# A GRU decoder's step: the new state by a scan over four terms with subtraction, the candidate gate second, and TensorE's loop boundary behind the state product

### What does this kernel compute?

```python
def _L1_xcond_ref(dec_seq, enc_hiddens, last_hidden, W_att, V_att, Wi, Uh, b):
    ...
    def step(h, x_t):
        hid = jnp.broadcast_to(h[:, None, :], (Bn, Sn, Hn))
        combined = jnp.concatenate([hid, enc_hiddens], axis=2)
        score = jnp.tanh(jnp.einsum('bsk,kh->bsh', combined, W_att))
        score = jnp.einsum('bsh,h->bs', score, V_att[:, 0])
        attn = jax.nn.softmax(score, axis=-1)
        context = jnp.einsum('bs,bsh->bh', attn, enc_hiddens)
        inp = jnp.concatenate([x_t, context], axis=1)
        gz, gr, gh = jnp.split(inp @ Wi + b, 3, axis=1)
        rz, rr, rh = jnp.split(h @ Uh, 3, axis=1)
        z = jax.nn.sigmoid(gz + rz)
        r = jax.nn.sigmoid(gr + rr)
        hh = jnp.tanh(gh + r * rh)
        h_new = z * h + (1.0 - z) * hh
        return (h_new, h_new)
    _, outs = jax.lax.scan(step, last_hidden, jnp.swapaxes(dec_seq, 0, 1))
```

### Which lines change?

The state was formed by a scan over three terms (the candidate's tanh, -h/2 from GpSimd, and the old state) with the factors 0, 1 and the share tz - 1, which a VectorE instruction of its own computed. Now the scan has four terms with the factors 0, -1, tz and 1, and it subtracts each term after the multiplication: the terms are the tanh, h, h and the tanh again, in a tile of their own. ScalarE writes tz straight into the factors and the candidate's tanh into two places in one instruction, and GpSimd writes the two middle terms in one instruction. The VectorE instruction for the share is gone.

The gate products and their scans come in the order R, N, Z, where they were R, Z, N. On TensorE the state product stands at the end of the half before, so that the loop's boundary lies between it and the two filler products, where it lay between the gate terms and the state product.

```diff
@@ -1050,7 +1050,7 @@
 
 
 
-        MIX = 3
+        MIX = 4
         state = sb("state", [P, GROUPS, PARTS, GB, MIX])
         halves = sb("halves", [P, GB])
         other_batch = sb("other_batch", [P, GB])
@@ -1060,9 +1060,11 @@
         ALL = 4 * PARTS
         steps = sb("steps", [P, GROUPS, GB, ALL])
         mix_steps = sb("mix_steps", [P, GROUPS, GB, MIX])
+        mix_terms = sb("mix_terms", [P, GROUPS, GB, MIX])
+        minus_halves = sb("minus_halves", [P, GB])
         s_select = sem("s_select")
         s_state = [sem(f"s_state{i}") for i in range(PARTS)]
-        s_neg_h = sem("s_neg_h")
+        s_old_h = sem("s_old_h")
         s_kept = sem("s_kept")
 
         def state_parts(g):
@@ -1112,7 +1114,9 @@
 
                 e.memset(steps[:, :, :, 0:1], 0.0)
                 e.memset(steps[:, :, :, PARTS:PARTS + 1], 0.0)
-                e.memset(mix_steps[:, :, :, 1:2], 1.0)
+                e.memset(mix_steps[:, :, :, 1:2], -1.0)
+                e.memset(mix_steps[:, :, :, MIX - 1:MIX], 1.0)
+                e.memset(minus_halves[:, :], -0.5)
                 e.affine_select(out=other_batch[:, :], in_=other_batch[:, :], compare_op=ALU.is_ge, fill=-1e30,
                                 base=0, pattern=[[-BLOCK, GB]], channel_multiplier=1).then_inc(s_select, 1)
                 e.wait_ge(s_select, 2)
@@ -1121,7 +1125,9 @@
                 for g in range(GROUPS):
                     cond = vecT[:, COND + g * GB:COND + (g + 1) * GB]
                     e.tensor_scalar(state[:, g, 0, :, MIX - 1], cond, -2.0, 1.0, ALU.mult, ALU.mult).then_inc(s_state[0], 1)
-                    e.tensor_scalar(state[:, g, 0, :, 1], cond, -1.0, 1.0, ALU.mult, ALU.mult).then_inc(s_neg_h, 1)
+                    for i in (1, 2):
+                        last = e.tensor_scalar(mix_terms[:, g, :, i], cond, 1.0, 1.0, ALU.mult, ALU.mult)
+                    last.then_inc(s_old_h, 1)
                 second_remainder(e, 0)
 
             @block.vector
@@ -1177,7 +1182,6 @@
             s_reset_zero = sem("s_reset_zero")
             s_newarg = sem("s_newarg")
             s_new = sem("s_new")
-            s_share = sem("s_share")
 
 
             hp_ps = [pair[2 + g][:, HALF - GB:HALF] for g in range(GROUPS)]
@@ -1209,26 +1213,26 @@
 
                 def two_steps(t):
                     t1 = value(t + 1)
-                    k = [value(t * GROUPS + n) for n in range(6)]
-                    half((1, t, k[2]), (0, t, k[1]))
-                    half((0, t1, k[3]), (1, t, k[2]))
-                    half((1, t1, k[4]), (0, t1, k[3]))
-                    half((0, value(t + 2), k[5]), (1, t1, k[4]))
+                    k = [value(t * GROUPS + n) for n in range(7)]
+                    half((1, t, k[2]), (0, t, k[1]), (0, k[3]))
+                    half((0, t1, k[3]), (1, t, k[2]), (1, k[4]))
+                    half((1, t1, k[4]), (0, t1, k[3]), (0, k[5]))
+                    half((0, value(t + 2), k[5]), (1, t1, k[4]), (1, k[6]))
 
                 K_END = S * GROUPS
-                half((0, 0, 1), None)
+                half((0, 0, 1), None, (1, 2))
                 with e.Fori(0, S - 2, 2) as t:
                     two_steps(t)
-                half((1, S - 2, K_END - 2), (0, S - 2, K_END - 3))
-                half((0, S - 1, K_END - 1), (1, S - 2, K_END - 2))
-                half((1, S - 1, K_END), (0, S - 1, K_END - 1))
-                half(None, (1, S - 1, K_END))
+                half((1, S - 2, K_END - 2), (0, S - 2, K_END - 3), (0, K_END - 1))
+                half((0, S - 1, K_END - 1), (1, S - 2, K_END - 2), (1, K_END))
+                half((1, S - 1, K_END), (0, S - 1, K_END - 1), None)
+                half(None, (1, S - 1, K_END), None)
 
             block = mem_c.enter_context(nc.Block())
 
             @block.gpsimd
             def _(e):
-                def half(att, upd):
+                def half(att, upd, ahead):
                     if upd is None:
                         return
                     g, t, k = upd
@@ -1236,8 +1240,9 @@
                     e.tensor_tensor(hall[:, g * GB:(g + 1) * GB, bass.ds(t, 1)],
                                     state[:, g, 0, :, MIX - 1:MIX], halves[:, :].rearrange("p (b o) -> p b o", o=1),
                                     ALU.mult).then_inc(s_kept, 1)
-                    e.tensor_tensor(state[:, g, 0, :, 1], state[:, g, 0, :, MIX - 1], halves[:, :],
-                                    ALU.mult).then_inc(s_neg_h, 1)
+                    e.tensor_tensor(mix_terms[:, g, :, 1:3], state[:, g, 0, :, MIX - 1:MIX].broadcast_to([P, GB, 2]),
+                                    minus_halves[:, :].rearrange("p (b o) -> p b o", o=1).broadcast_to([P, GB, 2]),
+                                    ALU.mult).then_inc(s_old_h, 1)
                 all_steps(e, half)
 
             @block.tensor
@@ -1309,34 +1314,36 @@
                         e.matmul(pair[2 + g][:, HALF + P:2 * HALF], ident_bf[:, :], enc_gate[:, i % B, 0, :],
                                  start=True, stop=True)
 
-                def half(att, upd):
-                    if att:
+                def half(att, upd, ahead):
+
+                    if att and upd:
                         g, t, k = att
-                        previous_state(g, k)
-                        if not upd:
-                            e.wait_ge(s_reset_zero, 2 * GROUPS)
-                            idle(g, 10)
-                            e.wait_ge(s_others, GROUPS)
-                        else:
-                            idle(g, 2)
+                        idle(g, 2)
                     if upd:
                         g, t, k = upd
                         prob_total(g, k)
                         gate(R, g)
+                        gate(N, g)
                         gate(Z, g)
-                        gate(N, g)
                     if att:
                         g, t, k = att
                         score(g, k, upd[2] if upd else None)
                         idle(g, 0 if upd else 6)
                         input_terms(g, t)
                         state_terms(g, k)
-
+                    if ahead:
+                        g, k = ahead
+                        previous_state(g, k)
+
+                previous_state(0, 1)
+                e.wait_ge(s_reset_zero, 2 * GROUPS)
+                idle(0, 10)
+                e.wait_ge(s_others, GROUPS)
                 all_steps(e, half)
 
             @block.scalar
             def _(e):
-                def half(att, upd):
+                def half(att, upd, ahead):
                     if att:
                         g, t, k = att
                         e.wait_ge(s_hp_ps, k)
@@ -1351,9 +1358,10 @@
                         e.wait_ge(s_arg[R], k)
                         e.activation(reset[:, g, :, 1], arg[:, g, 0, :, TERMS - 1], ACT.Tanh).then_inc(s_tr, 1)
                         e.wait_ge(s_arg[Z], k)
-                        e.activation(tz[:, g, :], arg[:, g, 1, :, TERMS - 1], ACT.Tanh).then_inc(s_tz, 1)
+                        e.activation(mix_steps[:, g, :, 2], arg[:, g, 1, :, TERMS - 1], ACT.Tanh).then_inc(s_tz, 1)
                         e.wait_ge(s_newarg, k)
-                        e.activation(state[:, g, 0, :, 0], new_arg[:, g, :, 1], ACT.Tanh).then_inc(s_new, 1)
+                        e.activation(mix_terms[:, g, :, ::MIX - 1], new_arg[:, g, :, 1:2].broadcast_to([P, GB, 2]),
+                                     ACT.Tanh).then_inc(s_new, 1)
                     if att:
                         g, t, k = att
                         e.wait_ge(s_scored, k)
@@ -1409,8 +1417,8 @@
                         g, t, k = upd
                         e.wait_ge(s_inv, k)
                         scan_gate(g, R, k)
+                        scan_gate(g, N, k)
                         scan_gate(g, Z, k)
-                        scan_gate(g, N, k)
                         e.wait_ge(s_tr, k)
                         e.wait_ge(s_arg[N], k)
 
@@ -1418,9 +1426,7 @@
                                              reset[:, g, :, :].rearrange("p b n -> p (b n)"),
                                              arg_new[:, g, :, :].rearrange("p b n -> p (b n)")[:, PARTS - 1::TERMS], 0.0,
                                              ALU.mult, ALU.add).then_inc(s_newarg, 1)
-                        e.wait_ge(s_neg_h, k)
-                        e.wait_ge(s_tz, k)
-                        e.tensor_scalar(mix_steps[:, g, :, MIX - 1], tz[:, g, :], 1.0, None, ALU.subtract).then_inc(s_share, 1)
+                        e.wait_ge(s_old_h, k)
                     if att:
                         g, t, k = att
                         e.wait_ge(s_score, k)
@@ -1428,10 +1434,10 @@
                     if upd:
                         g, t, k = upd
                         e.wait_ge(s_new, k)
-                        e.wait_ge(s_share, k)
-                        both = state[:, g, 0, :, :].rearrange("p b n -> p (b n)")
```

(7 more changed lines are left out.)

### Where does the old version spend its time?

The page is one execution under the profiler, slowest core; times in us unless marked ns, Lnnn a source line. Parts: engine busy times, 40 slices in busy tenths (PEclk is TensorE's granted clock), DMA queues, the critical chain, the costliest instruction groups (busy, mean ns, idle before and its releaser), DMA issues. The chain is left out here.

```text
span 1091.7 us, 62318 instructions
## 1 busy us (share of the span) xinstructions
PE 953.2 (87%) x24871; PEld 770.9 (71%) x24872; DVE 809.1 (74%) x4268; ACT 610.3 (56%) x2240; POOL 243.7 (22%) x724
## 2 busy tenths in 40 slices
PE   5776539999369999999999999999999999999972
PEld 3554415555138888888888888888888888888861
DVE  4888553444458888888888888888888888888877
ACT  4343213333126666666666666666666666667640
POOL 3443163666511111111111111111111111111110
PEclk9798569999779999999999999999999999999985
DMA  9700822111100000000000000000000000000000
GB/s 290 249 1 1 96 99 37 35 34 29 50 4 2 0 0 0 0 0 0 0 0 0 0 0 0 0 0 0 0 0 0 0 0 0 0 0 0 0 2 19
DMA packets 31603, 25.88 MB, mean 24 GB/s; under 512 B 10205, under 2 KB 24426, under 8 KB 31322
## 3 DMA queue, kind: packets, MB, share of 16 engines
q1 hardware_dynamic: 30074, 22.49, 8.1%
q0 software_dynamic: 1504, 3.09, 0.9%
HBM read 19.91 MB, written 5.66 MB: 23 GB/s over the span
## 5 line engine op out<-in xcount | busy, mean ns | idle before, releaser
L1284 PE MATMUL pair<-prob,enc_gate 128*128 128x24 bf16 x9216 | 271.9, 183 | 0.0
L1284 PEld LDWEIGHTS pair<-prob,enc_gate 128*128 128x128 bf16 x9216 | 250.7, 96 | 4.1
L1236 POOL TENSOR_TENSOR hall<-state,halves 128x4 f32 (+1 forms) x256 | 52.2, 204 | 648.6 <-DVE state L1433 648.6
L1346 ACT ACTIVATE bent<-enc_pre,hp 128x128 f32<-128x128 f32 x512 | 177.7, 394 | 8.4
L1369 DVE TENSOR_TENSOR prob<-prob 128x16 f32<-128x16 f32 x512 | 89.9, 176 | 70.9 <-ACT prob L1361 62.1
L1309 PE MATMUL pair<-enc_gate,ident_bf 128*128 128x384 bf16 x526 | 126.6, 323 | 0.0
L1302 PEld LDWEIGHTS pair<-V_rows,bent 128*32 128x32 f32 x8192 | 120.9, 111 | 0.0
L1395 DVE TENSOR_TENSOR args<-enc_pre,hp 128x256 f32<-128x256 f32 x256 | 108.9, 426 | 13.4 <-ACT hp L1343 13.0
L1302 PE MATMUL pair<-V_rows,bent 128*32 128x1 f32 x8192 | 115.6, 171 | 0.0
L1293 PE MATMUL pair<-bent,V_rows 128*32 128x128 f32 x2048 | 109.1, 285 | 1.6
L1348 ACT ACTIVATE bent<-args 128x256 f32<-128x256 f32 x256 | 102.4, 400 | 0.1
(11 more groups left out here) (244 smaller groups left out, 1683.1 us busy)
## 6 DMA issues: line engine op xcount, KB each, us to landing
W_sb<-in_L_ffn_W_dram SPq DMA_DIRECT2D x8, 1024.0 KB, 9.4
rows<-slots_in SPq DMA_DIRECT2D x31, 64.5 KB, 1.8
slots_in<-zeros SPq DMA_DIRECT2D x1, 1984.0 KB, 20.4
moe_g<-in_L_ffn_gamma_dram SPq DMA_DIRECT2D x1, 1024.0 KB, 20.0
moe_b<-in_L_ffn_beta_dram SPq DMA_DIRECT2D x1, 1024.0 KB, 13.3
gathered<-y_tok SPq DMA_DIRECT2D x8, 128.0 KB, 2.6
resid<-in_x_dram SPq DMA_DIRECT2D x1, 512.0 KB, 4.5
ctx_tok<-in_ctx_dram SPq DMA_DIRECT2D x1, 512.0 KB, 5.7
```

The source lines that it names most:

```text
L1284: last = e.matmul(gate_copies(c, g), enc_gate[:, g * CHUNKS + q, i, at:at + H], parts.broadcast_to([P, COPIES, PARTS, GB]), start=False, s ...
L1346: e.activation(bent[:, g, j, :], enc_pre[:, g * GB + j, :], ACT.Tanh, bias=hp[:, g, j:j + 1])
```

### How long did it take before?

| | before |
|---|---|
| median of 3 runs | 1093.68 us (1093.43 to 1096.57) |
| profiled execution, its own time | 1093.53 us |
| its span | 1091.7 us |
| PE busy | 953.2 us (87%) |
| DVE busy | 809.1 us (74%) |
| ACT busy | 610.3 us (56%) |
| POOL busy | 243.7 us (22%) |

### What happened to the run time?

Change in run time: -1.0%.

| | before | after |
|---|---|---|
| median | 1094.44 us (1093.43 to 1096.57, 4 runs) | 1083.05 us (1082.35 to 1084.3, 4 runs) |
| ratio, 95% interval | | 0.9895 (0.9876 to 0.9913) |
| span of the profiled execution | 1091.7 us | 1080.9 us |
| DVE busy, instructions | 809.1 us, 4268 | 777.4 us, 4012 |
| PE busy | 953.2 us | 944.7 us |

The kernel became 11.4 us faster. The 256 VectorE instructions that formed the share are gone, and nearly all of the gain lies in the decoder's loop.

What follows compares the result with a forecast made beforehand. It took the decoder to be bound by one 2.78 us cycle per half through TensorE and ScalarE; only the boundary's move counted, 63 x 0.13 = 8 us, so 1093.7 - 8 = 1085.5 us, range 1079 to 1092.

Steps and rivals of the forecast that it cites:

- What bounds the loop: Decoder's steps: one cycle crossing TensorE twice, through ScalarE's last tanh, 2.78 us a half; none of TensorE's idle time from VectorE's state.
- The boundary's price: TensorE's loop boundary, once per four halves, 63 times: 12.8 us idle ahead of the state product, 0.20 us each.
- Where the gap goes: Boundary moved behind the state product: part of the gap hides before the score product, 0.13 us won per trip, 8 us.
- The earlier state: VectorE: candidate second and dropped share bring state and maximum perhaps 0.15 us sooner, into slack, 0 to 0.02 us a half.
- The share: VectorE instruction dropped by the change, counted as 0.17 us on VectorE, its gain falling into slack.
- The fourth term "off the path": The state scan's fourth term, like the doubled writes of ScalarE and GpSimd, was said to lie off the path.

### Why was the prediction right in its time and wrong in its mechanism?

The words used here: a half is the time from one state product (TensorE's product on the new state) to the next; four halves are a trip of the hardware loop; the fillers are two products whose result nobody uses; the lead is the time from the end of the VectorE scan that forms the state to the start of the state product.

**The time.** The forecast was 1085.5 us, 8 us faster, in a range of 1079 to 1092. Measured were 1083.05 us against 1094.44, ratio 0.9895 (0.9876 to 0.9913). That the sum came so close is luck. It credited all of the gain to the boundary's move, 0.13 us a trip, and none to the work on VectorE. In the traces the half with the boundary became 0.24 us shorter, and the other three together 0.07 us longer. The move alone gained 0.02 us a trip.

**What bounds the loop: half right.** The prediction read one cycle of 2.78 us through TensorE and ScalarE and took VectorE to be in slack, since the profile puts none of TensorE's idle time down to the state. There was a second cycle through VectorE, of 2.81 us, hidden behind the boundary's pause: the state product behind each pause came late, and the lead of the next three ran down from 0.11 to 0.09 to 0.06 us. At 0.06 us the product waits for the state: that is its lead in every half once the boundary alone is moved. The idle time in the profile does not show this wait, since by their modelled ends the products ahead still ran; the lead shows it. Once the pause is gone, that cycle binds. With the boundary moved behind the two fillers and VectorE left alone, all four halves took 2.81 us, with a lead of 0.06 us in each.

**The boundary's price: right in kind, a little low.** It was read as 0.20 us of idle time per trip ahead of the state product. The half with it took 3.04 us where the others took 2.78 to 2.79, so 0.25 us, and after the change 2.80.

**Where the gap goes: wrong in the main.** The prediction said that part of it would "hide under the two-pass f32 product and the wait for the probabilities", so that 0.13 us a trip would be won, whatever VectorE did. With the boundary's move alone the kernel took 1091.9 us against 1093.76, hardly a gain: the state product started 0.06 us after the state, and the fillers 0.46 us behind the product where 0.24 are usual. A part did hide ahead of the score product, which waits for the last tanh: it came 0.12 us late where the fillers came 0.21 us late, and the half became 0.09 us shorter than before. The three other halves, now bound by the cycle through VectorE, together grew by 0.07 us and took nearly all of that back.

What hides the rest is the lead. In five kernels in which it lay between 0.05 and 0.20 us, the fillers always started 0.51 to 0.52 us after the state was ready. So the boundary directly behind the state product is passed in a time that counts from the new state, and if the state comes while the array still works through the products ahead, a part of the passage falls into that time. The Trainium skill ("Perfetto Trace Analysis", section Sequencer Loop) tells that a sequencer pushes engine instructions into a queue, where they wait for semaphores, while a control instruction starts to execute in its microcode. Were the wait for the state met in the queue alone, the boundary could be passed before the state was there; the constant 0.52 us speaks against that, and the measurement decides. Whether the sequencer itself stands at this wait was not measured, only inferred. Nor does this explain the boundary ahead of the state product: with it there, all else as after the change, it stood behind 52 short products and its 0.22 us showed in full.

**The earlier state: wrong, and the main miss.** The candidate second and the dropped share were put at 0 to 0.02 us a half, "into slack". They are what makes the move worth something: the lead rose from 0.06 us (boundary moved alone) to 0.20 us, the fillers came 0.32 and not 0.46 us behind the product, and the half with the boundary fell from 2.95 to 2.80 us. With the old gate order in the changed kernel the lead was 0.11 us and the time 1090.54 us against 1093.76. With one more VectorE instruction that delayed only the state by 0.07 us, the change won 7.5 us and not 11.4. With the boundary put back ahead of the state product, the rest of the change made the kernel slower, 1097.56 us against 1093.76.

**The share: wrong in kind.** The share is the VectorE instruction that formed tz - 1. It was counted as 0.17 us of VectorE's time. With the new order it would have been a wait: with the share kept, boundary and order moved, VectorE stood idle for 0.28 us ahead of it, until the tanh of Z was there, with the maximum queued behind, and the kernel took 1113.15 us against 1096.61. The fourth term, which lets ScalarE write the factor itself, is what makes the order usable.

**The fourth term "off the path": wrong, by 4.6 us in the kernel before.** It moves the states from 12 to 16 bytes apart. With rows that wide and nothing else of the change the kernel before took 1098.21 us against 1093.76; TensorE's last state products went from 204 to 223 ns, and the state product started 0.02 us later. After the change they show 224 ns and the halves without a boundary are up to 2.82 us long. What this costs inside the changed kernel was not measured apart.

**The main cause.** The pause of the loop's boundary on TensorE's path, 0.25 us once per trip, is taken off it by moving it behind the state product and by having the state ready 0.20 us before that product. The passage is 0.22 us long (0.52 us from the state to the fillers, where 0.30 are usual with a lead of 0.06 us). Of it 0.12 us now hide in the lead, and 0.10 us ahead of the score product. The half with the boundary fell from 3.04 to 2.80 us and a trip from 11.39 to 11.22 us, and 63 trips make 10.6 of the 11.4 us. The same can be had another way: with the boundary behind the fillers and VectorE unchanged, the kernel took 1087.54 us against 1096.61, ratio 0.9913 (0.9895 to 0.9931), an interval that overlaps that of the change. Whether both together would give more was not run.

### What carries over to other kernels?

Where the boundary of a hardware loop stands in an engine's order decides what it costs. Directly behind a wait that is met just in time it showed, behind two long products that wait for nothing it did not, and behind 52 short ones it showed in full. So try the places, long instructions that wait for nothing first, or have the awaited value ready earlier. An engine that looks slack in a loop with a pause may be next in line once the pause is gone: look at how its lead changes from one half to the next, not at its mean and not at the idle time alone. When the order on one engine changes, check each instruction that stands in line on another for an input that has become late.

### What did the runs show of the hardware?

- With TensorE's loop boundary behind one product that waits for the state, the next product started 0.51 to 0.52 us after the state was ready, in five kernels in which the lead varied from 0.05 to 0.20 us. Behind two fillers of 384 columns, the boundary left nothing to see: all halves 2.81 us. Behind 52 products of at most 128 columns it cost 0.22 us, with the state ready early.
- Bfloat16 operands taken from float32 values 16 bytes apart made 24-column products last 223 ns in the median instead of 204 at 12 bytes, and cost the kernel 0.42%. The same edit made a scan on VectorE take 192 ns instead of 182, which TensorE did not wait for.
